# TensorE's order within an attention step: second-slot side products between the values of the two units

**Profiler page.** The page is one execution under the profiler, slowest core; times in us unless marked ns, Lnnn a source line. Parts: engine busy times, 40 slices in busy tenths (PEclk is TensorE's granted clock), DMA queues, the critical chain, the costliest instruction groups (busy, mean ns, idle before and its releaser), DMA issues.

```text
span 1035.6 us, 32629 instructions
## 1 busy us (share of the span) xinstructions
PE 927.2 (90%) x13118; PEld 658.6 (64%) x13118; DVE 896.8 (87%) x1623; ACT 805.7 (78%) x1277; POOL 162.6 (16%) x163
## 2 busy tenths in 40 slices
PE   3989999999899999989999999999525999999995
PEld 2566567676667766656676666766323777777773
DVE  6899999999999999999999999999866976666664
ACT  5788898988888898898889889888536866666662
POOL 3020000001200005120000420000241232232322
PEclk9999999999999999999999999999756999999998
DMA  8700000370000045000005500002574423223331
GB/s 278 188 2 2 3 2 2 82 188 22 3 2 2 2 136 138 22 2 2 2 2 159 136 22 2 2 2 83 191 264 153 98 46 48 48 46 48 49 43 22
DMA packets 52368, 65.89 MB, mean 64 GB/s; under 512 B 3408, under 2 KB 48224, under 8 KB 52096
## 3 DMA queue, kind: packets, MB, share of 16 engines
q1 hardware_dynamic: 44560, 54.02, 18.2%
q0 software_dynamic: 7232, 9.60, 5.9%
q10 hardware_dynamic: 432, 0.19, 0.1%
HBM read 33.80 MB, written 30.00 MB: 62 GB/s over the span
## 4 chain that ended last, share of the span: by engine, by line
DVE 47%; PE 35%; ACT 8%; issue 5%; POOL 2%; DMA 1%; POOLq 0%; SPq 0%; ACTq 0%; DVEq 0%
DVE space L631 19%; DVE space L626 9%; DVE w L566 7%; PE ps L1378 6%; ACT space L474 4%; PE ps L1369 4%; PE ps L962 3%; PE ps L1371 3%; PE ps L1370 3%; PE ps L1380 3%; PE ps L920 3%; DVE space L639 2%; PE ps L1025 2%; POOL rows_by_expert L405 2%; PE ps L926 1%
## 5 line engine op out<-in xcount | busy, mean ns | idle before, releaser
L631 DVE SCALAR_TENSOR_TENSOR space<-space 128x1024 f16<-128x1024 f16 x256 | 311.4, 1218 | 12.6 <-ACT space L474 11.9
L474 ACT ACTIVATE space<-space 128x1024 f16<-128x1024 f32 x256 | 268.0, 1056 | 65.0 <-DVE space L626 64.4
L467 ACT ACTIVATE space<-ps 128x1024 f32<-128x1024 f32 x256 | 247.8, 1024 | 20.0 <-PE ps L962 19.8
L979 PE MATMUL ps<-w,space 128*128 128x65 f16 x2048 | 201.5, 195 | 6.3 <-DVE space L631 6.3
L981 PE MATMUL ps<-w,space 128*128 128x64 f16 x2048 | 201.5, 193 | 0.2 <-issue 0.2
L983 PE MATMUL ps<-spare,space 128*128 128x65 f16 x2048 | 201.1, 194 | 0.0
L979 PEld LDWEIGHTS ps<-w,space 128*128 128x128 f16 x2048 | 187.6, 98 | 13.3 <-DVE space L631 7.4
L981 PEld LDWEIGHTS ps<-w,space 128*128 128x128 f16 x2048 | 187.0, 99 | 4.6
L962 PE MATMUL ps<-w 64*128 64x512 f16 x1536 | 189.5, 380 | 0.5 <-ACT space L467 0.5
L983 PEld LDWEIGHTS ps<-spare,space 128*128 128x128 f16 x2048 | 187.1, 98 | 0.3 <-issue 0.3
L626 DVE TENSOR_SCALAR space<-space 128x1024 f32<-128x1024 f32 x256 | 165.9, 685 | 5.2 <-ACT space L467 4.4
(11 more groups left out here) (180 smaller groups left out, 1464.2 us busy)
## 6 DMA issues: line engine op xcount, KB each, us to landing
rows_by_expert<-blank SPq DMA_DIRECT2D x32, 530.0 KB, 12.5
w_even<-in_L_ffn_fc_w SPq DMA_DIRECT2D x12, 512.0 KB, 4.4
w_odd<-in_L_ffn_fc_w SPq DMA_DIRECT2D x12, 512.0 KB, 5.6
xf<-rows_by_expert SPq DMA_DIRECT2D x39, 132.5 KB, 2.2
w_even<-in_ctx SPq DMA_DIRECT2D x4, 1024.0 KB, 7.3
space<-in_L_ffn_fc_w SPq DMA_DIRECT2D x8, 512.0 KB, 9.8
x<-in_x SPq DMA_DIRECT2D x4, 512.0 KB, 7.1
space<-in_L_xattn_Wkv SPq DMA_DIRECT2D x2, 1024.0 KB, 14.3
```

The costliest lines, as they stand in the source:

```text
L467: act.activation(expo[:, u % E_RING], ps[:, bank:bank + 2, :].rearrange("p a b -> p (a b)"), ACT.Exp, scale=DH ** -0.5, bias=math.log(LO_S ...
L474: act.activation(p_hi[:, u % P_RING], expo[:, u % E_RING], ACT.Copy, scale=1 / LO_SCALE).then_inc(hi_done, 1)
L631: dve.scalar_tensor_tensor(out=p_lo[:, u % P_RING], in0=p_hi[:, u % P_RING], scalar=-LO_SCALE, in1=expo[:, u % E_RING], op0=ALU.mult, op1= ...
L979: pe.matmul(o_ps(h, n, OW), p_hi[:, slot, w], vals[:, parity, st, h, 0:OW], start=st == 0 and n == 0, stop=False, skip_group_check=True)
```

**Timings so far.**

- time, median of 3 runs: 1036.11 us (1034.88 to 1037.17)
- span of the profiled execution: 1035.6 us
- PE busy: 927.2 us, 90%
- DVE busy: 896.8 us, 87%
- ACT busy: 805.7 us, 78%
- mean granted TensorE clock: 0.966
- chain that ended last: DVE 47%, PE 35%, ACT 8%, issue 5%

**Task.**

```python
lat = layernorm(latents, ln_l_w, ln_l_b)
ctx = layernorm(context, ln_c_w, ln_c_b)
q = (lat @ Wq).reshape(b, n, H, D).transpose(0, 2, 1, 3)
kv = ctx @ Wkv
...
attn = jnp.einsum('bhnd,bhsd->bhns', q, k) * scale
attn = jnp.clip(attn, -11.0, 11.0)
attn = jax.nn.softmax(attn, axis=-1)
out = jnp.einsum('bhns,bhsd->bhnd', attn, v)
...
return out @ Wo + bo
```

**Patch.** In each attention step with an even j, PE issues the second slot's side products after the values of unit u and before those of unit u + 1. Nothing changes on the other engines.

```diff
                         scores(u + LEAD)
                         scores(u + LEAD + 1)
                     side(b, m, j)
+                    values(u)
                     side(b, m, j + 1)
-                    values(u)
                     values(u + 1)
```

**Forecast.** The prediction took DVE and PE, both packed, to set the attention part's pace in turn. It added 2.7 us of exits less about 2 us of relief: 1036.1 + 0.7 = 1036.8 us, range 1032.5 to 1041.

**After the run.** Change in run time: -0.15%.

| | before | after |
|---|---|---|
| time, median of 20 runs each | 1036.19 us (1034.88 to 1037.86) | 1034.73 us (1033.92 to 1036.27) |
| span of the profiled execution | 1035.6 us | 1032.7 us |
| first low part (DVE, unit 0) starts | 36.63 us | 35.45 us |
| last attention output normed | 739.08 us | 735.58 us |

The kernel became 1.46 us faster, a ratio of 0.9985 (95% interval 0.9978 to 0.9992). The profiled executions lie 2.9 us apart, twice as far, so the two traces are first taken apart, place by place.

A forecast was written before the change was run, and what follows sets the result against it.

The forecast's parts named there:

- Two engines are packed, and which one paces alternates: Attention part, 30 to 740 us: DVE busy 73.10 of 75 us in one stretch, PE 73.84 of 75 in another.
- The bank waits at the turn of the attention output are what can be given back, 2 to 3 us at most on the path: PE waits 8.2 us in 9 places for PSUM banks; one unit's values, about 0.7 us, would fill that wait.
- Leaving the values costs 0.09 us a step if a projection pays what the scores pay, 2.7 us in all: PE's extra exit from values to second-slot products: 0.12 us against 0.03, over about 30 PE-paced steps of 5.5 us.
- DVE's waits for the exponentials and PE's bank waits could be one chain, 0.7 us at 8 pairs: Strongest way to faster, in attention: 0.7 us won at 8 of 32 pairs, about 1030.5 us; chance of faster 0.30.

**Why the prediction was wrong.**

The measured outcome, 1034.73 us where 1036.8 was forecast (1032.5 to 1041), is a gain of 1.46 us (ratio 0.9985, 0.9978 to 0.9992) where a loss of 0.7 us was summed up. The range held the time; the direction and two terms of the sum were wrong.

**The main cause: PE's new order in the steps with j = 2, where long second-slot products stand.** With the new order at j = 2 alone the kernel took 1035.03 us, beside 1036.24 before (ratio 0.9990, 0.9981 to 1.0000); at j = 0 alone, or at j = 4 and 6 alone, no gain was clear (1036.33 and 1035.84 us beside 1036.24). Two things happen at j = 2.

- Order: the unit's values fill PE's wait of 0.2 to 0.3 us for the PSUM bank ahead of output products and logits. PE is late in these steps, so scores, exponentials and DVE's clip come earlier. Between traces with an undisturbed clock, from unit 0's low part (DVE's f16 remainder of the exponentials, one for each unit) to the last, the order at j = 2 alone is worth 0.54 us over that at j = 0 alone (696.50 against 697.04), the whole change 0.65 (696.39).
- Clock: behind the gate's logits, 16 matmuls of 8 columns next to 48 narrow values matmuls, the granted clock fell to 0.50 for 3.4 us in two of twelve such places in four traces with the old order, and in none of nine with values on both sides of the logits. One fall cost some 1.5 us by the end of attention, 1.23 of them at once. With the logits issued twice in the old order it fell in three places of three. With the new order in the three logits steps alone the kernel took 1035.61 us beside 1036.50, though by its trace the order itself is worth next to nothing there.

That a run of small matmuls lets the clock fall is shown. That the new order prevents it is likely and not proved. Two of twelve against none of nine can be chance. Of 73 runs of the kernel before 15 took over 1037 us, and of 41 runs of the three kernels with the new order at the logits none did, but two of these three were faster by the order too. And a kernel with the whole change but for the logits steps took 1035.33 us beside 1036.50 and never passed 1036.41 in 11 runs either. So of the 1.46 us some 0.6 are the order's, by the traces; the other 0.8 are left for the clock, about what one fall in every second execution would cost (two stood in the four traces), and that share stays open.

The steps of the prediction:

- *Two engines are packed, and which one paces alternates*: right. 25 of 32 pairs kept their length within 0.03 us, although PE's order changed in each.
- *The bank waits at the turn of the attention output are what can be given back, 2 to 3 us at most on the path*: the wrong place. They were filled, and gave nothing: with the new order at j = 0 alone, which moves just this turn, the kernel took 1036.33 us beside 1036.24. PE then waited 3.9 us longer for DVE's low part. The 0.6 us that the order did win stood at waits of 0.2 to 0.3 us that the prediction passed over, and they paid because they stood where PE was late.
- *Leaving the values costs 0.09 us a step if a projection pays what the scores pay, 2.7 us in all*: this term of the sum failed, and it alone turned the forecast into a loss. It measured nothing over the pitch inside the values: 0.030 us to a projection, turn or output product, against 0.127 us to the scores. With 62 more such exits (j = 4 and 6) the kernel took 1035.84 us beside 1036.24, no slower. The scores differ in that their weights cover 64 rows (64\*128), all others 128. The Trainium skill, TensorEngine Tiling (Array Packing), section Key Properties, says that a change of the tiling mode, not of the tile alone, drains TensorE. The trace agrees: the extra 0.097 us appears at the joint where the weights change from 128 rows to 64, and at the way back, from the scores to a projection, it takes 0.308 us where the pitch of such wide matmuls is 0.216.
- *DVE's waits for the exponentials and PE's bank waits could be one chain, 0.7 us at 8 pairs*: right in kind, and wrong in place and size. The chain is there behind the long products at j = 2, and it gave 0.6 us in all. The time named for it, 1030.5 us, lay outside the forecast's own range.
- *The clock*: the prediction left it out. The granted clock was 0.98 in the stretch from 480 to 555 us before, and behind that stood one fall of some 1.5 us.

With the exit at zero the sum would have been 1036.1 less 2, near the measured time, but by luck: the 2 us of relief were placed at a turn whose waits gave nothing.

**What to carry to other kernels.**

Filling a wait of a packed engine pays only where that engine is the late one: look at who waits for it next, not at how long it waits; the largest waits (8.2 us here) were the harmless ones, since they stood where PE was ahead, and the small ones ahead of long products were worth filling. Price a joint between two kinds of matmuls from the same joint, not from one whose weight tile has another height. Count what a fall of the clock costs at the end of the part, not at the place: here 1.23 us had become some 1.5. When a gain is near 0.1%, put the traces side by side at one marker in each unit, after taking out the start-up, and read the granted clock at every place where they part.

**What the runs showed of the hardware.**

- The granted clock can fall to half while PE is busy: for 3.4 us right behind f32 matmuls of 8 columns, at all three places of one trace with 32 of them (PE busy 3.70 of 3.70 us ahead of the third), and at two places of twelve with 16 of them in the old order. The Trainium skill, TensorE: Matmul & The Clock Gate, section HAM oscillation — how this bites in real kernels, puts such falls down to gaps in which PE waits. At these places PE had idled 0.28 us at most (nothing ahead of the third with 32), so the measurement decides: small matmuls can do it as well. The fall at 55 to 57 us does stand behind a wait, of 2.44 us for a PSUM bank, in five traces of five, and it is gone in the three traces in which values fill that wait.
- What a fall costs depends on who paces. The one at 490.1 us cost some 1.5 us by the end of attention, 1.23 of them at once; in the same trace one at 56.6 us cost nothing that can be seen (the distance to the changed kernel's trace was 1.18 us ahead of it and 1.17 us at the end of that pair), because DVE paced there.
- A higher mean clock need not be a shorter time. The runs with the new order at j = 4 and 6 alone had a mean granted clock of 0.968, like those of the whole change, where the kernel before had 0.966 to 0.967; they took 1035.84 us and those of the whole change 1034.73.
- Going from weights of 128 rows to weights of 64 took 0.097 us more than the pitch, and the way back 0.092 us more (0.308 against 0.216).
- The start varies by 1.7 us from one execution to another, 35.42 to 37.12 us up to the same instruction. The clock's first rise comes at 20.1 to 30.1 us, and the late starts (36.63 to 37.12 us) are those with the rise at 29.1 us or later.
